# Causal mask of the second score pass: minimum on VectorE instead of mask products on TensorE

## The chip, the cores and the metric

One core of a Trainium2 chip runs the whole program. The metric is the device time of one launch in microseconds; the time before is 2130.68 us, the median of 3 runs (2127.78 to 2131.8). The core has five engines: TensorE (PE, with its weight loads as PEld), VectorE (DVE), ScalarE (ACT), GpSimd (POOL) and SyncE (SP, here a queue that issues DMAs). Each works through its own instructions in order, and semaphores tie them together.

## The reference

16 sequences of 512 tokens with 256 features pass through a layer norm, and then through causal attention with 16 heads of 16 dimensions, a mixture of 32 experts (top 4 of each token) and a shared expert; all are added to the input. The change touches the causal softmax:

```python
q, k = _rope(q, k)
scale = 1.0 / np.sqrt(Dh)
scores = jnp.einsum('bqhd,bkhd->bhqk', q, k) * scale
causal = jnp.triu(jnp.ones((S, S), dtype=bool), k=1)
scores = jnp.where(causal, -jnp.inf, scores)
attn = jax.nn.softmax(scores, axis=-1)
out = jnp.einsum('bhqk,bkhd->bqhd', attn, v).reshape(B, S, H * Dh)
return out @ Wo.T
x = x + _L0_attn_ref(xn, ...) + _L0_ffn_ref(xn, ...)   # xn = layernorm(x)
```

## The kernel before

Phase A goes over the 16 sequences, one a pass: layer norm, rotary q and k, attention, shared expert, router, and the scattering of token rows into regions by expert. The later phases run the experts on blocks of 128 rows and add up the results. Only phase A is touched.

The 16 heads are worked in 4 groups of 4 (`g`). A group has two score passes. The first, `s1`, computes scores with queries as rows, in 6 units: TensorE fills a unit of PSUM (`ps_u`, two units of two banks, taken in turn by `s1` and `s2`), adds the mask on the diagonal block as a product of the bfloat16 identity with `mask_qk` (L978), and VectorE reduces it to negated row maxima (`neg`, L720). `negsplit` splits the maxima into two parts (L731, L732), `negT` transposes them on TensorE (L988), ScalarE copies them and SyncE stores them as extra rows of `q_st`. The second pass, `s2`, computes scores with keys as rows, so that the maximum is already subtracted, in 5 units: L1005 makes the scores and L1016 adds `mask_kq` (zeros and -1e30) to the diagonal blocks of all four heads' key tiles as a product with the identity, two matmuls a unit. ScalarE takes the exponential of 1024 columns into `probs` (L597; the trace names the first of its two buffers after `we_d`, in which it lies). `av` multiplies by the values in four steps, one for each key tile `kt` (L1033); `kt` 0 reads units 0 and 1, `kt` 1 and 3 read units 2 and 3, `kt` 2 reads unit 4. `avT` (L741 to L754) transposes and normalises on VectorE.

The order of all steps is written out by hand in one list, `ORDER` (L80 to L97). `run` (L333) walks it for every engine, and each engine issues the part of a step that is its own, so the list is the order on every engine at once. Steps of the next sequence's front (`lnA` to `lnC`, `xT`, `qk`, `vr`, `part0`, `stack`, `route`, `rank`) are mixed in; the last pass leaves them out. `route` (L767 to L792) is VectorE's top-4 choice; `qk` multiplies by the rotary tables on VectorE (L687 to L690), and GpSimd adds and splits the result (L483, L487). Before the change `av(g, 0)` waits until all 5 exponentials of its group are done (`S["probs"]`).

Of the kernel before, what the change touches and what calls it, by code (L numbers as in the profile page):

```python
# [30 lines left out]
ALU = mybir.AluOpType  # L31
# [3 lines left out]
P = 128  # L35
BATCH, SEQ, D = 16, 512, 256
NT = SEQ // P
KC = D // P
NH, DH = 16, 16
NG, GH = 4, 4  # L40
# [9 lines left out]
HALF = 64  # L50
NCH = 2 * KC
SCALE = DH ** -0.5
NEG = -1e30
ROW = D + 2
REGION = TOKENS - P
RB = REGION // P
# [11 lines left out]
NU2 = len(S2_PIECES)  # L68


def hold(eng, passed):
# [9 lines left out]
    ("rankC",), ("gate", 0), ("placeV",), ("copy", 0), ("scat", 0), ("s1", 0, 0), ("gth", 0), ("up", 0), ("s1", 0, 1),  # L81
    ("copy", 1), ("scat", 1), ("s1", 0, 2), ("gate", 1), ("s1", 0, 3), ("s1", 0, 4), ("gth", 1), ("up", 1), ("lnA",),
    ("gate", 2), ("s1", 0, 5), ("negsplit", 0), ("gth", 2), ("s1", 1, 0), ("up", 2), ("s1", 1, 1), ("copy", 2),
    ("ent2",), ("negT", 0), ("scat", 2), ("copy", 3), ("scat", 3), ("gate", 3), ("lnB",), ("lnC",), ("gth", 3), ("up", 3), ("s2", 0, 0), ("s2", 0, 1), ("s2", 0, 2), ("s1", 1, 2), ("xT", 0),
# [10 lines left out]
    ("exps",), ("stack", 1), ("down", 0), ("down", 1), ("rankA",), ("av", 3, 0), ("av", 3, 1), ("av", 3, 2),  # L95
    ("av", 3, 3), ("avT", 3), ("rankB",), ("down", 2), ("down", 3), ("oproj", 0), ("oproj", 1),
]  # L97

# [95 lines left out]
def phase_a(nc, sb_, sem, ident, identb, iota_e, counts, we_gu, we_d, ps_g, ps_u, ps_av, x, wqkvr, wgu_e, wd_e, wo, wgu_s, wd_s, bias,  # L194
            rope_cos, rope_sin, values, sum_dram):
    stack = ExitStack()
    with stack:
# [65 lines left out]
        q_st = sb("q_st", [P, NH // 2, SEQ], F32R)  # L263
# [59 lines left out]
        def done(name, b, k):  # L323

            return b * TIMES[name] + k + 1
# [108 lines left out]
        def _(pool):  # L434
            made = [0]

            def const(ins):

                made[0] += 1
                ins.then_inc(consts, 1)  # L440
                pool.wait_ge(consts, made[0])

            def zeros_kept(value, base, mult, step):

                const(pool.memset(tri_f[:], 0.0))
                const(pool.affine_select(out=tri_f[:], in_=tri_f[:], compare_op=ALU.is_ge, fill=value, base=base,
                                         pattern=[[step, P]], channel_multiplier=mult))

# [17 lines left out]
                            allow_small_or_imprecise_dtypes=True))  # L466
            zeros_kept(NEG, 0, 1, -1)
            const(pool.tensor_copy(mask_qk[:], tri_f[:]))
            zeros_kept(NEG, 0, -1, 1)
            const(pool.tensor_copy(mask_kq[:], tri_f[:]))  # L470
            zeros_kept(1.0, 0, 1, -1)
            const(pool.tensor_copy(before[:], tri_f[:]))
# [164 lines left out]
        def _(dve):  # L637
# [73 lines left out]
            def s1(b, step, env):  # L711
# [4 lines left out]
                if u == 0:  # L716
# [4 lines left out]
                                        ps[:, :, 0:nk * n].rearrange("p a (k n) -> p a k n", n=n), AX.X, ALU.max,  # L721
                                        negate=True).then_inc(S["row_max"], 1)

            def negsplit(b, step, env):
# [161 lines left out]
            def loaded(b, step, env):  # L886
                if step[1] == 0:
                    dve.wait_ge(w_front, 16 * 3)
                else:
# [4 lines left out]
            run(dve, {"lnA": ln_a, "lnB": ln_b, "lnC": ln_c, "qk": qkv, "gth": gated, "up": hidden, "s1": s1, "negsplit": negsplit,  # L894
                      "avT": avT, "oproj": oproj, "route": route, "rankA": rank_a, "rankB": rank_b, "rankC": rank_c,
                      "ent2": ent2, "fill_rows": fill_rows, "loaded": loaded})
            back.closed()
# [2 lines left out]
        def _(pe_):  # L900
# [92 lines left out]
            def s2(b, step, env):  # L993

                _, g, u = step
                ps = unit_of(step, env)
                if isinstance(b, int) and (b, g, u) == (0, 0, 0):
                    pe_.wait_ge(consts, N_CONSTS)
                if u == 0:
                    pe_.wait_ge(neg_rows[g % 2], 32 * (2 * b + g // 2 + 1))  # L1000
                for lo, kt, k in S2_PIECES[u]:
                    n, h = SEQ - kt * P, 2 * g + k
                    for a in range(2):
                        rows = slice(HALF * a, HALF * a + MROWS)
                        nc.tensor.matmul(ps[:, a, lo:lo + n], k_st[rows, h, kt * P:(kt + 1) * P],  # L1005
                                         q_st[rows, h, kt * P:SEQ], start=(lo == 0), stop=False, skip_group_check=True)
                for a in range(2):
                    if u < 2:
                        dst, rhs = ps[:, a, 0:P], mask_kq[:]
                    else:  # L1010
                        if u < 4:
                            dst = ps[:, a, :].rearrange("p (k n) -> p k n", n=P)[:, 0:NT:3, :]
                        else:
                            dst = ps[:, a, :].rearrange("p (k n) -> p k n", n=2 * P)[:, :, 0:P]
                        rhs = mask_kq[:].rearrange("p (o n) -> p o n", o=1).broadcast_to([P, 2, P])
                    ins = nc.tensor.matmul(dst, identb[:], rhs, start=False, stop=True, skip_group_check=True)  # L1016
                ins.then_inc(pe["s2"], 1)

            def av_(b, step, env):

                _, g, kt = step
                if kt == 0:
                    pe_.wait_ge(S["probs"], done("probs", b, NU2 * g + NU2 - 1))
                    pe_.wait_ge(av_out, NG * b + g)
                    if g == 0:
                        pe_.wait_ge(v_placed, b + 1)
# [476 lines left out]
```

## Time and profile before

| | before |
|---|---|
| median of 3 runs | 2130.68 us |
| profiled execution, its own time | 2136.27 us |
| its span, first to last instruction | 2134.2 us |
| mean granted TensorE clock | 0.913 |
| TensorE busy | 1829.7 us (86%) |
| VectorE busy | 1385.9 us (65%) |
| ScalarE busy | 802.7 us (38%) |
| GpSimd busy | 738.5 us (35%) |

Phase A ends near 1485 us, the experts near 2000, and the rest is the final addition, bound by transfers. Busy time of matmuls is modelled, since they overlap; the distance between the starts of two of them is the better price. PEclk is the clock that TensorE was granted, as a share of 2.4 GHz; 0.50 is 1.2 GHz.

### The profile page before, as it was taken

What the parts mean: (1) busy time and instruction counts of PE and PEld (TensorE: products, weight loads), DVE (VectorE), ACT (ScalarE), POOL (GpSimd) and SP (SyncE); (2) the same over time, 40 slices, a digit from 0 to 9 for tenths busy, and PEclk for the clock granted to TensorE, in tenths of its full rate; (3) what the DMA queues carried; (4) which work ended last, traced back from release to release, by engine and by line L of the source; (5) the groups of instructions that cost most, each with busy time, mean ns of one, the idle gap of its engine ahead of it and who ended that gap; (6) DMA issues with size and microseconds to landing.
All of it is one profiled execution on the core that took longest, in us unless ns stands there. A gap on an engine that the chain in (4) does not pass through costs nothing. (4 is left out here: it accounts for less than half of the span.)

```text
span 2134.2 us, 40313 instructions
## 1 busy us (share of the span) xinstructions
PE 1829.7 (86%) x10417; PEld 1098.2 (51%) x10418; DVE 1385.9 (65%) x3467; ACT 802.7 (38%) x1667; POOL 738.5 (35%) x736
## 2 busy tenths in 40 slices
PE   5899999999999999998999899978899999999400
PEld 2444554545545455454554445534688888888300
DVE  5667667676586766867667676652566666666487
ACT  2334334343343433434334343422344444444200
POOL 5313314133141331413314133162355555555300
PEclk8998999889898899999999999976899999999755
DMA  6261642616426064261642616457455555555399
GB/s 134 59 110 31 119 56 73 109 33 116 54 76 109 27 122 50 80 109 32 117 54 76 109 33 117 56 156 234 127 173 170 171 171 172 167 172 174 119 349 327
DMA packets 168041, 253.02 MB, mean 119 GB/s; under 512 B 24757, under 2 KB 116798, under 8 KB 168000
## 3 DMA queue, kind: packets, MB, share of 16 engines
q1 hardware_dynamic: 118528, 159.91, 36.2%
q0 software_dynamic: 27648, 71.65, 9.4%
q10 hardware_dynamic: 21824, 20.98, 3.1%
q8 instruction: 18, 0.29, 0.1%
q14 instruction: 23, 0.19, 0.0%
HBM read 112.54 MB, written 92.70 MB: 96 GB/s over the span
## 5 line engine op out<-in xcount | busy, mean ns | idle before, releaser
L497 POOL DMA_INDIRECT values<-we_gu,slot x256 | 249.1, 973 | 762.3 <-ACT we_gu L577 547.9
L720 DVE TENSOR_REDUCE neg<-ps_u 128x2 f32<-128x768 f32 (+3 forms) x384 | 391.7, 1043 | 174.5 <-PE ps_u L978 170.3
L1241 POOL DMA_INDIRECT y_dram<-yb_all,xg x288 | 283.4, 984 | 226.7 <-issue 165.8
L958 PE MATMUL ps_g<-we_gu 128*128 128x512 f32 x512 | 248.8, 620 | 0.4
L974 PE MATMUL ps_u<-k_st,q_st 48*128 48x128 f32 (+3 forms) x1024 | 188.2, 405 | 58.7 <-DVE neg L720 38.8
L597 ACT ACTIVATE we_d<-ps_u 128x1024 f32<-128x1024 f32 x160 | 161.5, 1022 | 166.6 <-PE ps_u L1016 158.1
L597 ACT ACTIVATE probs<-ps_u 128x1024 f32<-128x1024 f32 x160 | 158.8, 1021 | 160.7 <-PE ps_u L1016 160.6
L1005 PE MATMUL ps_u<-q_st,k_st 50*128 50x512 f32 (+3 forms) x1024 | 173.4, 398 | 44.2 <-DVE neg L720 13.6
L974 PEld LDWEIGHTS ps_u<-k_st,q_st 48*128 48x128 f32 x1024 | 89.2, 191 | 199.2 <-issue 74.4
L1293 PE MATMUL ps_u<-we_d,h_t 128*128 x576 | 173.6, 383 | 0.0
L569 ACT ACTIVATE we_gu<-ps_g 128x512 f32<-128x512 f32 x64 | 38.2, 597 | 331.1 <-PE ps_g L958 331.1
L1384 DVE TENSOR_SCALAR wh<-xg 128x1 f32<-128x1 f32 x288 | 44.3, 154 | 174.7 <-ACT tnh L1188 155.6
L1005 PEld LDWEIGHTS ps_u<-q_st,k_st 50*128 50x128 f32 x1024 | 89.8, 203 | 127.9 <-ACT probs L597 38.0
L1279 PE MATMUL ps_g<-we_gu,x_t 128*128 x576 | 150.6, 384 | 3.8 <-issue 3.8
L1279 PE MATMUL ps_av<-we_gu,x_t 128*128 x576 | 149.9, 383 | 1.6 <-issue 1.6
L483 POOL TENSOR_TENSOR we_d<-we_d 128x512 f32<-128x512 f32 x64 | 81.2, 1269 | 176.3 <-DVE we_d L690 173.4
L958 PEld LDWEIGHTS ps_g<-we_gu 128*128 128x128 f32 x512 | 94.6, 198 | 85.4 <-issue 78.4
L1377 DVE COPY x_t<-ps_g 128x256 f32<-128x256 f32 x288 | 120.5, 418 | 11.6 <-PE ps_g L1268 9.7
L978 PE MATMUL ps_u<-mask_qk,identb 128*128 128x128 bf16 (+1 forms) x768 | 126.6, 248 | 0.0
L1045 PE MATMUL ps_u<-w_d,hid 128*128 128x256 f32 x512 | 122.5, 394 | 1.2
L1202 ACT ACTIVATE yb_all<-ps_u 128x256 f32<-128x256 f32 x288 | 110.6, 384 | 31.0 <-PE ps_u L1293 4.7
L939 PE MATMUL ps_g<-we_gu 128*128 128x512 f32 x256 | 121.7, 598 | 0.0
(177 smaller groups left out, 2958.0 us busy)
## 6 DMA issues: line engine op xcount, KB each, us to landing
xg<-values SPq DMA_DIRECT2D x288, 129.0 KB, 2.1
ys<-y_dram SPq DMA_DIRECT2D x64, 512.0 KB, 5.4
q_st<-we_gu SPq DMA_DIRECT2D x192, 128.0 KB, 6.9
k_st<-we_gu SPq DMA_DIRECT2D x192, 128.0 KB, 9.3
we_gu<-x SPq DMA_DIRECT2D x16, 512.0 KB, 10.0
xres<-x SPq DMA_DIRECT2D x16, 512.0 KB, 8.9
sum_dram<-osum SPq DMA_DIRECT2D x16, 512.0 KB, 8.1
we_gu<-wgu_e ACTq DMA_DIRECT2D x16, 512.0 KB, 5.4
```

What stands on the lines that cost most here:

```text
L497: pool.indirect_dma_start(values[:, :], bass.IndirectOffsetOnAxis(ap=slot[:, k:k + 1], axis=0), xs[:, t % 2, j, :], None).then_inc(scatter ...
L597: nc.scalar.activation(probs[g % 2][:, u, :], ps_u[env[1][step][0]][:, :, :].rearrange("p a n -> p (a n)"), ACT.Exp, scale=SCALE).then_inc ...
L720: nc.vector.tensor_reduce(neg[:, g % 2, i, :, k0:k0 + nk], ps[:, :, 0:nk * n].rearrange("p a (k n) -> p a k n", n=n), AX.X, ALU.max, negat ...
L939: ins = nc.tensor.matmul(ps[:, :], w_qkvr[:, c, lo:lo + P], xn_t[:, c, :], start=(c == 0), stop=(c == KC - 1))
L958: ins = nc.tensor.matmul(ps[:, :], w_gu[:, c, lo:lo + P], xn_t[:, c, :], start=(c == 0), stop=(c == KC - 1))
L974: nc.tensor.matmul(ps[:, a, k * n:(k + 1) * n], q_st[rows, h, i * P:(i + 1) * P], k_st[rows, h, 0:n], start=(k == 0), stop=False, skip_gro ...
L978: ins = nc.tensor.matmul(dst, identb[:], mask_qk[:].rearrange("p (o n) -> p o n", o=1).broadcast_to([P, nk, P]), start=False, stop=True, s ...
L1005: nc.tensor.matmul(ps[:, a, lo:lo + n], k_st[rows, h, kt * P:(kt + 1) * P], q_st[rows, h, kt * P:SEQ], start=(lo == 0), stop=False, skip_g ...
L1045: nc.tensor.matmul(ps[:, t // 2, (t % 2) * D:(t % 2 + 1) * D], hid[:, m, t * P:(t + 1) * P], w_d[:, m, :], start=(t % 2 == 0 and m == 0), ...
L1241: pool.indirect_dma_start(y_dram[:, :], bass.IndirectOffsetOnAxis(ap=ent[k][:, 0:1], axis=0), yb[k][:, :], None, bounds_check=TOKENS * TOP ...
L1279: ins = nc.tensor.matmul(ps_gu[s][:, 0:2 * HE], x_t[s][:, c * P:(c + 1) * P], w_gu[:, bass.ds(e, 1), c, :], start=(c == 0), stop=(c == KC ...
L1293: nc.tensor.matmul(ps_y[s][:, 0:D], h_t[s][:], w_d[:, bass.ds(e, 1), :], start=True, stop=True).then_inc(y_ps, 1)
```

## The change

TensorE's second pass no longer adds the mask; the scores above the diagonal stay as they are and go through the exponential. VectorE then takes the minimum of the diagonal blocks of `probs` and a triangle that holds 0 where the key lies after the query and 1e38 elsewhere, in place. A new step `mask` does this in three operations a head group: units 0 and 1 (4 blocks of 128 columns), units 2 and 3 (8 blocks), unit 4 (4 blocks). Each waits for its exponentials, and `av(g, kt)` for `kt` 0, 1 and 2 waits for the operations counted by the semaphore `masked`, in place of the wait for all exponentials. Twelve `mask` steps are put into `ORDER`. GpSimd builds the new triangle with as many instructions as the old.

```diff
-NEG = -1e30
+NEG, KEEP = -1e30, 1e38
...
+... ("s2", 0, 2), ("mask", 0, 0), ("s1", 1, 2), ("xT", 0),
...
+    ("s1", 1, 5), ("negsplit", 1), ("part0", 0), ("s2", 0, 4), ("mask", 0, 1), ("qk", 1), ("negT", 1), ("s1", 2, 0),
+    ("s1", 2, 1), ("av", 0, 0), ("mask", 0, 2), ("av", 0, 1), ("part0", 1), ("s1", 2, 2), ("s2", 1, 0), ("av", 0, 2), ("av", 0, 3),
     ("s1", 2, 3), ("s1", 2, 4), ("s1", 2, 5), ("avT", 0), ("qk", 2), ("s2", 1, 1),
+    ("s2", 1, 2), ("mask", 1, 0), ("negsplit", 2), ("s2", 1, 3), ("part0", 2), ("qk", 3), ("s2", 1, 4), ("mask", 1, 1), ("negT", 2),
+    ("vr", 2), ("s1", 3, 0), ("s1", 3, 1), ("part0", 3), ("av", 1, 0), ("mask", 1, 2), ("av", 1, 1), ("av", 1, 2),
     ("av", 1, 3), ("s1", 3, 2), ("s2", 2, 0), ("s1", 3, 3), ("s1", 3, 4), ("s2", 2, 1),
+    ("avT", 1), ("s2", 2, 2), ("mask", 2, 0), ("s2", 2, 3), ("vr", 3), ("s1", 3, 5), ("negsplit", 3), ("route",),
+    ("s2", 2, 4), ("mask", 2, 1), ("negT", 3), ("av", 2, 0), ("mask", 2, 2), ("av", 2, 1), ("av", 2, 2), ("av", 2, 3), ("s2", 3, 0),
+    ("s2", 3, 1), ("avT", 2), ("stack", 0), ("s2", 3, 2), ("mask", 3, 0), ("s2", 3, 3), ("rank",), ("s2", 3, 4), ("mask", 3, 1),
+    ("exps",), ("stack", 1), ("down", 0), ("down", 1), ("rankA",), ("av", 3, 0), ("mask", 3, 2), ("av", 3, 1), ("av", 3, 2),
...
-            zeros_kept(NEG, 0, -1, 1)
+            zeros_kept(0.0, 0, -1, 1, KEEP)
...
+            def mask(b, step, env):
+                _, g, i = step
+                u0, nu = ((0, 2), (2, 2), (4, 1))[i]
+                dve.wait_ge(S["probs"], done("probs", b, NU2 * g + u0 + nu - 1))
+                at = probs[g % 2][:, u0:u0 + nu, :].rearrange("p u n -> p (u n)")
...
+                nc.vector.tensor_tensor(diag, diag, upper, ALU.min).then_inc(masked, 1)
...
-                                         q_st[rows, h, kt * P:SEQ], start=(lo == 0), stop=False, skip_group_check=True)
-                for a in range(2):
...
-                    ins = nc.tensor.matmul(dst, identb[:], rhs, start=False, stop=True, skip_group_check=True)
+                                               q_st[rows, h, kt * P:SEQ], start=True, stop=True, skip_group_check=True)
...
                 _, g, kt = step
+                if kt < 3:
+                    pe_.wait_ge(masked, 3 * (NG * b + g) + kt + 1)
                 if kt == 0:
-                    pe_.wait_ge(S["probs"], done("probs", b, NU2 * g + NU2 - 1))
```

## Rows read from the trace of the kernel before

**Rows 1.** The page: span, and part 1, busy time of each engine
```profile
span 2134.2 us, 40313 instructions
...
PE 1829.7 (86%) x10417; PEld 1098.2 (51%) x10418; DVE 1385.9 (65%) x3467; ACT 802.7 (38%) x1667; POOL 738.5 (35%) x736
```

**Rows 2.** Windows: length, busy PE, PEld, DVE, ACT, POOL, then PEclk, DMA share, GB/s
```profile
499.00:589.00 90.00, 85.42 (x497) 43.99 (x496) 61.99 (x133) 36.16 (x52) 25.75 (x25) 0.92 0.43 78
```

**Rows 3.** Osum's line: count, duration min/median/max, first and last start
```profile
L762 DVE TENSOR_TENSOR osum<-ps_u,xres x32: 691/692/693, 137.7 to 1485.3; 128x512 f32<-128x512 f32 x32
```

**Rows 4.** Groups by line and form: busy us, mean ns; the second pass's mask products
```profile
L1016 PE MATMUL ps_u<-mask_kq,identb 128*128 128x256 bf16 x384 | 84.1, 305 | 0.0
...
L1016 PE MATMUL ps_u<-mask_kq,identb 128*128 128x128 bf16 x256 | 37.3, 228 | 0.0
```

**Rows 5.** Timeline of PE: start us, us, engine, line, count [idle before]; second-pass units
```profile
515.33 0.28 PE L1016 MATMUL ps_u<-mask_kq,identb 128*128 128x128 bf16 x2
515.55 0.51 PE L1005 MATMUL ps_u<-q_st,k_st 50*128 50x512 f32 x2
...
526.54 0.39 PE L1016 MATMUL ps_u<-mask_kq,identb 128*128 128x256 bf16 x2
526.77 1.88 PE L939 MATMUL ps_g<-we_gu 128*128 128x512 f32 x4
```

**Rows 6.** Groups by line and form: VectorE additions of two float32 operands in SBUF
```profile
L1453 DVE TENSOR_TENSOR red<-ys 128x512 f32<-128x512 f32 x64 | 44.2, 690 | 28.3 <-DMA ys<-y_dram 27.1
...
L1455 DVE TENSOR_TENSOR red<-red 128x256 f32<-128x256 f32 x64 | 27.2, 425 | 2.2
```

**Rows 7.** Single lines: duration ns min/median/max; negsplit's second half and GpSimd's rotary addition
```profile
L732 DVE TENSOR_TENSOR neg_p<-neg,neg_p x64: 175/177/1265, 65.4 to 1457.9; 128x16 fp32r<-128x16 f32 x64
...
L483 POOL TENSOR_TENSOR we_d<-we_d x64: 1258/1268/1310, 20.8 to 1346.0; 128x512 f32<-128x512 f32 x64
```

**Rows 8.** Timeline of DVE, groups 0 and 1 of one pass
```profile
533.14 0.96 DVE L720 TENSOR_REDUCE neg<-ps_u 128x2 f32<-128x768 f32 x1 [0.47 <-PE ps_u L978]
535.28 3.22 DVE L720 TENSOR_REDUCE neg<-ps_u 128x2 f32<-128x768 f32 x3 [1.18 <-PE ps_u L978]
538.42 0.71 DVE L741 STREAM_TRANSPOSE av<-ps_av 128x512 f32<-128x512 f32 x1
...
542.16 1.26 DVE L732 TENSOR_TENSOR neg_p<-neg,neg_p 128x16 fp32r<-128x16 f32 x1
...
545.83 1.98 DVE L720 TENSOR_REDUCE neg<-ps_u 128x4 f32<-128x512 f32 x2 [0.38 <-PE ps_u L978]
549.48 0.96 DVE L720 TENSOR_REDUCE neg<-ps_u 128x2 f32<-128x768 f32 x1 [1.66 <-PE ps_u L978]
```

**Rows 9.** Timeline of PE, group 1's av products and the step after
```profile
546.48 2.36 PE L1033 MATMUL ps_av<-probs,v_pad 128*32 128x512 f32 x32
548.77 0.45 PE L974 MATMUL ps_u<-k_st,q_st 48*128 48x384 f32 x2
```

**Rows 10.** Timeline of PE: maxima's transposes, group 2's av products, s2(3,0)
```profile
560.74 0.58 PE L988 MATMUL ps_g<-ident_r,neg_p 128*8 128x128 f32 x4 [0.56 <-DVE neg_p L732]
561.29 4.50 PE L1033 MATMUL ps_av<-we_d,v_pad 128*32 128x512 f32 x32
565.72 0.79 PE L1005 MATMUL ps_u<-q_st,k_st 50*128 50x512 f32 x2
```

**Rows 11.** Timeline of DVE: first and last operation of route
```profile
560.59 0.29 DVE L770 TENSOR_TENSOR lg<-logits,bias_bc 128x128 f32<-128x128 f32 x1
...
564.61 0.18 DVE L792 TENSOR_TENSOR base<-counts,region 128x32 f32<-128x32 f32 x1
```

**Rows 12.** Timeline of ACT: group 3's five exponentials
```profile
566.78 4.91 ACT L597 ACTIVATE probs<-ps_u 128x1024 f32<-128x1024 f32 x5 [4.83 <-PE ps_u L1016]
```

**Rows 13.** Windows of 5 us, columns as in rows 2
```profile
555.00:560.00 5.00, 5.00 (x20) 2.51 (x18) 1.45 (x2) 2.23 (x4) 0.00 (x0) 0.50 0.00 0
...
565.00:570.00 5.00, 4.45 (x42) 2.34 (x36) 1.40 (x3) 3.21 (x4) 0.00 (x0) 0.85 1.00 141
```

More of the change, by code:

```diff
@@ L83 @@
     ("gate", 2), ("s1", 0, 5), ("negsplit", 0), ("gth", 2), ("s1", 1, 0), ("up", 2), ("s1", 1, 1), ("copy", 2),
-    ("ent2",), ("negT", 0), ("scat", 2), ("copy", 3), ("scat", 3), ("gate", 3), ("lnB",), ("lnC",), ("gth", 3), ("up", 3), ("s2", 0, 0), ("s2", 0, 1), ("s2", 0, 2), ("s1", 1, 2), ("xT", 0),
+    ("ent2",), ("negT", 0), ("scat", 2), ("copy", 3), ("scat", 3), ("gate", 3), ("lnB",), ("lnC",), ("gth", 3), ("up", 3), ("s2", 0, 0), ("s2", 0, 1), ("s2", 0, 2), ("mask", 0, 0), ("s1", 1, 2), ("xT", 0),
     ("xT", 1), ("xT", 2), ("s1", 1, 3), ("xT", 3), ("s1", 1, 4), ("s2", 0, 3), ("vr", 0), ("qk", 0), ("vr", 1),
[2 rows of a table removed]
[2 rows of a table added]
     ("s1", 2, 3), ("s1", 2, 4), ("s1", 2, 5), ("avT", 0), ("qk", 2), ("s2", 1, 1),
[2 rows of a table removed]
[2 rows of a table added]
     ("av", 1, 3), ("s1", 3, 2), ("s2", 2, 0), ("s1", 3, 3), ("s1", 3, 4), ("s2", 2, 1),
[3 rows of a table removed]
-    ("exps",), ("stack", 1), ("down", 0), ("down", 1), ("rankA",), ("av", 3, 0), ("av", 3, 1), ("av", 3, 2),
[2 rows of a table added]
+    ("s2", 3, 1), ("avT", 2), ("stack", 0), ("s2", 3, 2), ("mask", 3, 0), ("s2", 3, 3), ("rank",), ("s2", 3, 4), ("mask", 3, 1),
+    ("exps",), ("stack", 1), ("down", 0), ("down", 1), ("rankA",), ("av", 3, 0), ("mask", 3, 2), ("av", 3, 1), ("av", 3, 2),
     ("av", 3, 3), ("avT", 3), ("rankB",), ("down", 2), ("down", 3), ("oproj", 0), ("oproj", 1),
@@ L310, in phase_a @@
         summed, part0_ready = sem("summed"), sem("part0_ready")
+        masked = sem("masked")
         passed_pool, passed_dve, passed_sp = sem("passed_pool"), sem("passed_dve"), sem("passed_sp")
@@ L441, in const, with zeros_kept @@
                 pool.wait_ge(consts, made[0])
-            def zeros_kept(value, base, mult, step):
-                const(pool.memset(tri_f[:], 0.0))
+            def zeros_kept(value, base, mult, step, kept=0.0):
+                const(pool.memset(tri_f[:], kept))
                 const(pool.affine_select(out=tri_f[:], in_=tri_f[:], compare_op=ALU.is_ge, fill=value, base=base,
@@ L722, in s1 @@
                                         negate=True).then_inc(S["row_max"], 1)
+            def mask(b, step, env):
[3 more added lines that the diff above has]
+                at = probs[g % 2][:, u0:u0 + nu, :].rearrange("p u n -> p (u n)")
+                if i == 0:
+                    diag = at.rearrange("p (w n) -> p w n", n=SEQ)[:, :, 0:P]
+                elif i == 1:
+                    diag = at.rearrange("p (w k n) -> p w k n", k=NT, n=P)[:, :, 0:NT:NT - 1, :]
+                else:
+                    diag = at.rearrange("p (w n) -> p w n", n=2 * P)[:, :, 0:P]
+                if i == 1:
+                    upper = mask_kq[:].rearrange("p (o k n) -> p o k n", o=1, k=1).broadcast_to([P, 4, 2, P])
+                else:
+                    upper = mask_kq[:].rearrange("p (o n) -> p o n", o=1).broadcast_to([P, 4, P])
+                nc.vector.tensor_tensor(diag, diag, upper, ALU.min).then_inc(masked, 1)
             def negsplit(b, step, env):
@@ L892, in loaded @@
                     nc.vector.tensor_scalar(region[:], iota_e[:], float(REGION), None, ALU.mult)
-            run(dve, {"lnA": ln_a, "lnB": ln_b, "lnC": ln_c, "qk": qkv, "gth": gated, "up": hidden, "s1": s1, "negsplit": negsplit,
+            run(dve, {"lnA": ln_a, "lnB": ln_b, "lnC": ln_c, "qk": qkv, "gth": gated, "up": hidden, "s1": s1, "mask": mask, "negsplit": negsplit,
                       "avT": avT, "oproj": oproj, "route": route, "rankA": rank_a, "rankB": rank_b, "rankC": rank_c,
@@ L1004, in s2 @@
                         rows = slice(HALF * a, HALF * a + MROWS)
-                        nc.tensor.matmul(ps[:, a, lo:lo + n], k_st[rows, h, kt * P:(kt + 1) * P],
-                                         q_st[rows, h, kt * P:SEQ], start=(lo == 0), stop=False, skip_group_check=True)
-                for a in range(2):
[L1008 to L1015, printed above, removed]
-                    ins = nc.tensor.matmul(dst, identb[:], rhs, start=False, stop=True, skip_group_check=True)
+                        ins = nc.tensor.matmul(ps[:, a, lo:lo + n], k_st[rows, h, kt * P:(kt + 1) * P],
+                                               q_st[rows, h, kt * P:SEQ], start=True, stop=True, skip_group_check=True)
                 ins.then_inc(pe["s2"], 1)
```

7 rows, old and new, of the table ORDER are left out of this document.

## The prediction

> **What bounds the kernel now.** I read the page's span and busy times first. TensorE is busy 86% of the span and VectorE 65% [rows 1], so the naive reading is that TensorE work is worth its full time and VectorE has room. That share is a mean over stages, so next comes one pass of the batch loop. The osum rows give its period: the first starts at 137.7 us and the last, the second of its pair some 1.6 us after the first, at 1485.3 us, so 15 periods are 1346 us and one is 89.7 us [rows 3]. In a stretch of 90 us TensorE is busy 85.4 and VectorE 62.0 us, with 28 us idle [rows 2]. What counts is where that idle time lies. Both engines take the steps in one common order, and the two score units of PSUM pass back and forth between TensorE, VectorE (first pass) and ScalarE (second pass), so a late VectorE operation stops TensorE one or two steps later. The timelines of both engines over one pass therefore carry the argument. Only the 16 passes of phase A are touched; the expert phase and the last one stay as they are.
>
> **What is removed.** The second pass drops ten mask products a head group, 640 in all: 384 of 256 columns and 256 of 128 [rows 4]. Their busy means, 305 and 228 ns, overlap each other. The price is the distance between starts: after the score products the mask pair starts at 515.33 and the next scores at 515.55; for the wide form it is 526.54 to 526.77 [rows 5]. That is 0.22 us a unit at the full clock, 1.1 us a head group, 4.4 us a pass, 70 us in 16 passes if all of it were on the path. It is also the most that can be gained.
>
> **What is added.** Three minima a head group on VectorE, over 4 x 128, 8 x 128 and 4 x 128 columns of float32 in SBUF, with the triangle as second SBUF operand. No such row exists before. The nearest are two-operand SBUF additions: 690 ns for 512 columns, 425 ns for 256 [rows 6]. The slope is (690 - 425)/256 = 1.035 ns a column, so 1024 columns cost 690 + 530 = 1220 ns. The triangle is bfloat16 and repeats along the row; nothing in the rows prices that, so the lower bound is half (two elements a step) and the upper one the float32 value plus a tenth for the stepped pattern. I take the float32 value, since two of the three tensors are of that type: 0.69 + 1.22 + 0.69 = 2.6 us a group, 10.4 us a pass, VectorE from 62 to 72 of 90 us. The Trainium skill, VectorE: DVE Perf Modes, section What auto-detection actually checks, gives the fast two-element mode only where every tensor is 16-bit; no row here shows a mixed case. By that page the half price falls away.
>
> **The port.** L732 is tiny, 177 ns at the median, yet up to 1265 ns, as long as GpSimd's tensor operation L483, 1268 ns [rows 7]. At 542.16 it takes 1.26 us, right when GpSimd adds the rotated halves [rows 8]. So a VectorE operation with two SBUF operands can wait a whole GpSimd one. Every minimum is of that kind: zero to 1.3 us for each that meets the rotary work. The Trainium skill, SBUF — State Buffer, section Who interferes with whom, calls it an exclusive lock in which the one that starts second blocks fully. By that rule GpSimd is blocked by a minimum too, so a minimum that starts first can also move the wait away from L732.
>
> **Group 0.** Its first minimum waits for exponentials that are done by then and comes between other work; it delays the reductions by 0.6 us, which the mask products saved in the same places pay for. The second and third (1.2 + 0.65 us) come ahead of reductions for which TensorE waits. VectorE's idle times there are 0.47 and 1.18 us [rows 8], but the third also holds av(0,2) itself. Between 0 (all absorbed) and 1.8 us (none), I take 0.9 us: VectorE reaches the transpose of group 0, now at 538.42, 0.9 us later.
>
> **Group 1.** From 538.42 VectorE works without a gap to 545.5, idles 0.38 us, reduces to 547.8, and idles 1.66 us before 549.48 [rows 8]. After the change this chain starts 0.9 us later and gets 0.65 us (before negsplit) and 1.2 us (before the two reductions), so the reductions end at 547.8 + 2.75 - 0.38 = 550.2. Then comes the third minimum: 550.8. L732 waits only because GpSimd starts 40 ns ahead of it; where the first minimum, coming between, changes who starts first, up to 1.1 us goes and it is 549.7. av(1,2) needs it. The group's av products now start at 546.48 and end at 548.77 [rows 9]; two thirds of that lies before av(1,2), which puts its start at about 548.05. It comes 1.65 to 2.75 us later: **+2.2 us**. The chain behind it (reduction, next scores, reduction) is paced by VectorE, so the shift is carried on whole.
>
> **Group 2.** This is the largest term. On VectorE, route stands between negsplit 3 and mask(2,1). It runs without a gap from 560.59 to 564.8 [rows 11], over 20 instructions. No step of TensorE waits for it before the rank product. In the new order av(2,1) waits for mask(2,1), queued behind it: done at 564.75 + 1.22 = 565.97. TensorE transposed the row maxima at 560.74, began av(2) at 561.29 and s2(3,0) at 565.72, all at the low clock [rows 10]. Now it does av(2,0), stops until 566.02, and av(2,1) to av(2,3) still need 1.4 us at the full clock (2.3 us for all four less 0.9 for the first, from group 1, which ran at full clock [rows 9]) or 2.75 us at the low one. s2(3,0) starts at 567.4 or 568.8, not 565.72: +1.7 or +3.1. In a pass whose clock was full, 2.65 us becomes 6.65: +4.0. **+3.3 us**, ends 1.7 and 5.4 (full before, low after).
>
> **Savings that stay.** Behind the VectorE-paced chain, s2(2,2) and s2(2,3) give back 0.22 us each, up to twice that at the low clock. In group 3 the five exponentials of 0.98 us follow each other and set the pace [rows 12], so only the first unit's 0.22 us remains: **-0.7 us**, ends -0.4 and -1.5. Group 3's minima stand in VectorE's idle time beside the down products, which cover 1.3 us of rankA and 0.65 us of minimum: nothing.
>
> **Clock.** The granted clock was 0.50 from 555 to 560 and 0.85 from 565 to 570 [rows 13], after the short waits around 550 and again full once TensorE had run without a gap from 561. The new stop ends at 566, so the low clock should last some microseconds longer, mostly under exponentials that pace anyway: +0.2 us net, with ends -1 (x arrives relatively earlier behind the stack transfers, where VectorE now waits for it) and +2.
>
> **Moved waits.** av(g,0) no longer waits for all five exponentials, which in these passes were done: nothing. GpSimd makes the same number of constants; no transfer is moved.
>
> **Sum.** 2.2 + 3.3 - 0.7 + 0.2 = 5.0 us a pass; 15 passes, 75 us. The last pass has no route, no rotary step: +1. The profiled execution took 2136.3 us (span 2134.2 and 2.1 around it), so it would take 2212; it stands 5.6 us above the median of the runs, 2130.7, which gives **2207 us**.
>
> **Rivals.**
> Faster: VectorE's 28 idle microseconds hide all minima and TensorE keeps its 1.1 us a group. 2131 - 70 = 2061 us, or 2075 with group 3 paced by ScalarE (0.9 us a pass less). For it: the busy shares. Against: route in front of mask(2,1). The point from which it decides: mask(2,1) done within about 1.4 us of the neg transposes; rows 10 and 11 say 5.3. Chance 0.09.
> Even: only group 2 stalls and groups 0, 1 and 3 keep 3.3 us: net zero a pass, 2131, up to 2160 where half of group 1's delay appears. For it: VectorE's gaps of 1.66 and 0.38 us. Chance 0.10, of which 0.04 lies within 0.2%.
> Half-priced minima: group 1 gives about +1.0 and group 2 +2.6, 3.1 us a pass in sum, 2178; in the range, part of the forecast's chance.
> Low clock: the stop keeps the clock low through down, av(3) and oproj, some 13 us of TensorE work at full clock. Half of it lost is +6 us a pass, 2207 + 90 = 2297. For it: in rows 13 the clock recovers only after gapless work, and the new stop is the longest in the pass. Against: the down products run gapless right behind. The Trainium skill, TensorE: Matmul & The Clock Gate, section HAM oscillation, tells of kernels that fall back to half clock at each wait. Chance 0.07 for over 2255.
>
> **How the numbers follow.** The ends of the terms taken all at once give 1.65 + 1.7 - 1.5 - 1 = 0.9 us and 2.75 + 5.4 - 0.4 + 2 = 9.8 us a pass; as they are independent, I go half the way to each: 2.9 and 7.4 us, 2175 and 2243. The open price of the minimum (2178, or a tenth more) and the port widen that to 2160 to 2255, which is the forecast: chance 0.74. Low clock 0.07, even 0.10, faster 0.09. To leave out no more than 2 in 10, the range reaches down to 2150, into the even case, and up to 2260. Some 0.2% is what a measurement of this kernel can tell from no change. Slower by over that: 0.74 + 0.07 + 0.05 = 0.86; same 0.04; faster 0.10.
>
> **What would show it.** After: TensorE idle before the av products (L1033's line) with VectorE's minimum as releaser, near 4 us once a pass (group 2) and 1 to 2 us once (group 1); the period at 94 to 95 us; minima of 0.69 and 1.22 us with a few of up to 2.5; VectorE busy by some 166 us more; the units of s2 0.43 us apart where nothing waits. Wrong if av(2,1) doesn't wait, if the minima cost half, or if the period falls.

## The result and the profile after

The changed kernel takes 2263.29 us (median of 8 runs, 2261.93 to 2264.86) against 2131.52 us before: ratio 1.062, 95% interval 1.0608 to 1.0632, slower by 132 us where 76 were forecast. The page of the changed kernel, its span and part 1:

```profile
span 2263.5 us, 39549 instructions
...
PE 1847.2 (82%) x9777; PEld 1103.2 (49%) x9778; DVE 1538.7 (68%) x3659; ACT 797.7 (35%) x1667; POOL 770.4 (34%) x736
```

Against [rows 1] the 640 matmuls are gone, and yet TensorE is busy for 17 us more. VectorE is busy 153 us more, not the 166 forecast, with 192 instructions more. The mean granted clock fell from 0.913 to 0.856. One pass in the windows view of the changed kernel (columns as in [rows 2]), and osum's line:

```profile
536.00:636.00 100.00, 87.65 (x456) 46.07 (x455) 71.33 (x143) 34.77 (x50) 27.77 (x24) 0.83 0.39 71
```

```profile
L781 DVE TENSOR_TENSOR osum<-ps_u,xres x32: 691/692/693, 147.0 to 1615.5; 128x512 f32<-128x512 f32 x32
```

From the first osum to the last it is 1468.5 us, not 1347.6 [rows 3], and the first one comes 9.3 us later. Behind the last one nothing changed (648.0 us, before 648.9). The whole loss is in phase A. The fifteen passes with a next sequence hold 132 us of it, 8.8 each; the last pass took 101.5 us, before 103.3.

**The minima.** Their price is the forecast one; the line's durations and who waits for it, in the changed kernel:

```profile
L741 DVE TENSOR_TENSOR we_d<-we_d,mask_kq x96: 649/689/1227, 74.4 to 1589.2; 128x512 f32<-128x512 f32 x64, 128x1024 f32<-128x1024 f32 x32
L741 DVE TENSOR_TENSOR probs<-probs,mask_kq x96: 681/693/1227, 101.5 to 1600.9; 128x512 f32<-128x512 f32 x64, 128x1024 f32<-128x1024 f32 x32
...
  PE ps_av L1043: 67.7, 45
```

The medians near 690 ns are those of the 512-column form, and 1227 ns is the 1024-column one: the bfloat16 triangle makes nothing cheaper. 45 times TensorE sits idle before an av product for a minimum, 67.7 us in all.

**Group 2.** TensorE's and VectorE's timelines of the changed kernel, at the place of [rows 10, 11]:

```profile
608.75 0.59 PE L1007 MATMUL ps_g<-ident_r,neg_p 128*8 128x128 f32 x4 [1.10 <-DVE neg_p L751]
609.27 1.94 PE L1043 MATMUL ps_av<-we_d,v_pad 128*32 128x512 f32 x8
614.21 2.79 PE L1043 MATMUL ps_av<-we_d,v_pad 128*32 128x384 f32 x24 [3.00 <-DVE we_d L741]
616.92 1.22 PE L1024 MATMUL ps_u<-q_st,k_st 50*128 50x512 f32 x4
```

```profile
608.60 0.29 DVE L789 TENSOR_TENSOR lg<-logits,bias_bc 128x128 f32<-128x128 f32 x1
...
612.62 0.19 DVE L811 TENSOR_TENSOR base<-counts,region 128x32 f32<-128x32 f32 x1
612.93 1.83 DVE L741 TENSOR_TENSOR we_d<-we_d,mask_kq 128x1024 f32<-128x1024 f32 x2
```

Route runs first, then the minimum, and av(2,1) stands still for 3.00 us. From the transposes to s2(3,0) it is 8.17 us, before 4.98 [rows 10]: +3.2 us. Over fourteen passes the mean is +3.9, since in seven of them TensorE did this stretch in 3.7 to 4.0 us before, at or near the full clock.

**Group 1.** TensorE's timeline:

```profile
594.17 1.71 PE L1043 MATMUL ps_av<-probs,v_pad 128*32 128x512 f32 x16
596.99 0.86 PE L1043 MATMUL ps_av<-probs,v_pad 128*32 128x256 f32 x16 [1.10 <-DVE probs L741]
597.77 0.44 PE L993 MATMUL ps_u<-k_st,q_st 48*128 48x384 f32 x2
```

av(1,2) waits 1.10 us, as described. The step behind starts 61.2 us after the pass's first osum (536.57), before 55.3 after that of its pass (493.48): +5.9 us, of which the stretch at group 0, below, already holds 3.4. The other 2.5 lie between negT(1) and this step, and every pass but the last has them (22.4 to 22.5 us, before 20.0 to 20.1).

**Group 0's front.** This the prediction doesn't have. TensorE, changed kernel, from s2(0,0) to s1(1,5):

```profile
557.70 0.73 PE L1024 MATMUL ps_u<-q_st,k_st 50*128 50x512 f32 x4
559.32 0.50 PE L1024 MATMUL ps_u<-q_st,k_st 50*128 50x384 f32 x4 [0.89 <-ACT we_d L598]
560.24 0.45 PE L993 MATMUL ps_u<-k_st,q_st 48*128 48x384 f32 x2 [0.42 <-ACT we_d L598]
...
565.53 2.29 PE L967 MATMUL ps_g<-we_gu 128*128 128x288 f32 x4
567.62 3.46 PE L958 MATMUL ps_g<-we_gu 128*128 128x512 f32 x4
570.91 1.13 PE L967 MATMUL ps_g<-we_gu 128*128 128x288 f32 x4
571.98 0.49 PE L993 MATMUL ps_u<-k_st,q_st 48*128 48x512 f32 x2
```

The same places in the kernel before:

```profile
516.73 0.50 PE L1005 MATMUL ps_u<-q_st,k_st 50*128 50x384 f32 x4 [0.46 <-ACT we_d L597]
...
521.70 1.14 PE L948 MATMUL ps_g<-we_gu 128*128 128x288 f32 x4
522.68 1.88 PE L939 MATMUL ps_g<-we_gu 128*128 128x512 f32 x4
524.39 1.13 PE L948 MATMUL ps_g<-we_gu 128*128 128x288 f32 x4
525.46 0.50 PE L974 MATMUL ps_u<-k_st,q_st 48*128 48x512 f32 x2
```

The columns that the mask products took are now waits for ScalarE's exponentials (0.89 and 0.42 us), so they bring next to nothing here. Behind them the clock falls. The windows of the changed kernel (PEclk is third from the end):

```profile
555.00:560.00 5.00, 3.93 (x15) 1.55 (x13) 4.55 (x20) 3.13 (x4) 1.94 (x2) 1.00 0.09 30
560.00:565.00 5.00, 4.76 (x22) 2.64 (x24) 4.11 (x8) 2.64 (x6) 3.87 (x4) 0.55 0.30 106
565.00:570.00 5.00, 5.00 (x11) 2.83 (x12) 1.14 (x1) 1.50 (x3) 1.96 (x3) 0.50 0.22 79
...
615.00:620.00 5.00, 4.19 (x34) 1.89 (x28) 1.67 (x4) 2.24 (x3) 0.00 (x0) 0.50 1.07 123
620.00:625.00 5.00, 5.00 (x24) 3.89 (x25) 3.29 (x9) 2.85 (x4) 0.00 (x0) 0.50 1.08 125
```

From 565 to 570 TensorE is busy without a gap at 1.2 GHz: the vr and qk products take 6.45 us, in the pass of before 3.76. This is not one pass's accident. From s1(1,2) to s1(1,5) the changed kernel takes 10.1 to 12.2 us in each of its first fifteen passes, and the kernel before takes 7.4 to 7.8 in fourteen of them. The second low stretch, known from [rows 13], now lasts into the first down products, which take 5.47 us and not 3.65:

```profile
621.69 5.54 PE L1055 MATMUL ps_u<-w_d,hid 128*128 128x256 f32 x16
627.16 2.36 PE L1043 MATMUL ps_av<-probs,v_pad 128*32 128x512 f32 x32
```

Before:

```profile
570.72 3.72 PE L1045 MATMUL ps_u<-w_d,hid 128*128 128x256 f32 x16
574.37 2.36 PE L1033 MATMUL ps_av<-probs,v_pad 128*32 128x512 f32 x32
```

### The profile page after: what moved, and what is told of

Read it like the earlier page. It is cut to its first block and busy times, and to the rows that moved or that the text cites. A ratio compares the mean times of both kernels' runs of the same rounds, so it can differ in the third digit from the quotient of the medians.

```text
span 2263.5 us, 39549 instructions
## 1 busy us (share of the span) xinstructions
PE 1847.2 (82%) x9777; PEld 1103.2 (49%) x9778; DVE 1538.7 (68%) x3659; ACT 797.7 (35%) x1667; POOL 770.4 (34%) x736
## 5 line engine op out<-in xcount | busy, mean ns | idle before, releaser
L977 PE MATMUL ps_g<-we_gu 128*128 128x512 f32 x512 | 244.6, 611 | 0.0
L993 PE MATMUL ps_u<-k_st,q_st 48*128 48x128 f32 (+3 forms) x1024 | 197.2, 423 | 52.9 <-DVE neg L721 26.8
L598 ACT ACTIVATE probs<-ps_u 128x1024 f32<-128x1024 f32 x160 | 154.9, 1024 | 208.8 <-PE ps_u L1024 208.7
L1024 PEld LDWEIGHTS ps_u<-q_st,k_st 50*128 50x128 f32 x1024 | 97.7, 229 | 162.5 <-ACT probs L598 61.2
L484 POOL TENSOR_TENSOR we_d<-we_d 128x512 f32<-128x512 f32 x64 | 100.6, 1572 | 221.0 <-DVE we_d L691 221.0
L1043 PE MATMUL ps_av<-we_d,v_pad 128*32 128x512 f32 (+3 forms) x1024 | 114.4, 581 | 51.3 <-DVE we_d L741 51.3
L1055 PE MATMUL ps_u<-w_d,hid 128*128 128x256 f32 x512 | 149.3, 456 | 2.8 <-ACT probs L598 2.4
L958 PE MATMUL ps_g<-we_gu 128*128 128x512 f32 x256 | 138.0, 665 | 0.0
L1055 PEld LDWEIGHTS ps_u<-w_d,hid 128*128 128x128 f32 x512 | 116.4, 233 | 29.8 <-ACT probs L598 6.5
```

The lines of the kernel that those rows point to most:

```text
L598: nc.scalar.activation(probs[g % 2][:, u, :], ps_u[env[1][step][0]][:, :, :].rearrange("p a n -> p (a n)"), ACT.Exp, scale=SCALE).then_inc ...
L958: ins = nc.tensor.matmul(ps[:, :], w_qkvr[:, c, lo:lo + P], xn_t[:, c, :], start=(c == 0), stop=(c == KC - 1))
L977: ins = nc.tensor.matmul(ps[:, :], w_gu[:, c, lo:lo + P], xn_t[:, c, :], start=(c == 0), stop=(c == KC - 1))
L993: nc.tensor.matmul(ps[:, a, k * n:(k + 1) * n], q_st[rows, h, i * P:(i + 1) * P], k_st[rows, h, 0:n], start=(k == 0), stop=False, skip_gro ...
L1024: ins = nc.tensor.matmul(ps[:, a, lo:lo + n], k_st[rows, h, kt * P:(kt + 1) * P], q_st[rows, h, kt * P:SEQ], start=True, stop=True, skip_g ...
L1055: nc.tensor.matmul(ps[:, t // 2, (t % 2) * D:(t % 2 + 1) * D], hid[:, m, t * P:(t + 1) * P], w_d[:, m, :], start=(t % 2 == 0 and m == 0), ...
```

## The experiments

They fall into three questions: what the missing products do, what the minima do, and which mix is best. Beside them the kernel before took 2129 to 2131 us.

The table gives for each run where a pass became longer or shorter against before. A stretch runs from the start of its first matmul on TensorE to the start of the next stretch's; each figure is the mean of passes 2 to 15, in us, from one profiled execution of each kernel. That of before was 5.6 us slower than its median, 0.4 a pass, so a difference of a few tenths in the sum says little. From av(3) to the next pass no run differs. The first stretch has a wait of its own: VectorE starts the next layer norm (L651, `lnA`) when the next `x` has landed, and TensorE then waits for the maxima behind it. The idle time ahead of that line, in us, and how often; first before, then the changed kernel:

```profile
L651 DVE BATCH_NORM_STATS2 stats<-we_gu x64: 406/409/430, 4.4 to 1307.9; 128x6 f32<-128x256 f32 x64
...
  DMA we_gu<-x: 29.7, 16
```

```profile
L652 DVE BATCH_NORM_STATS2 stats<-we_gu x64: 407/410/428, 4.3 to 1427.0; 128x6 f32<-128x256 f32 x64
...
  DMA we_gu<-x: 11.5, 2
```

In passes 2 to 15 TensorE stands idle for 1.2 us a pass in this stretch before the change and for nothing after it: the longer pass gives `x` the time to land.

| | s1(0,0) to s2(0,0): gate, up | s2(0,0) to negT(1): scores, vr, qk | negT(1) to s1(3,2): groups 0, 1 | s1(3,2) to negT(3): s2(2) | negT(3) to s2(3,0): av(2) | s2(3,0) to down: s2(3) | down(0), down(1) | sum |
|---|---|---|---|---|---|---|---|---|
| before | 19.5 | 13.9 | 20.1 | 11.3 | 4.3 | 4.9 | 3.7 | |
| changed | -1.5 | +2.9 | +2.4 | -0.5 | +3.9 | -0.2 | +1.8 | +8.8 |
| run 1 | -1.2 | +3.3 | -0.3 | -0.2 | +0.6 | -0.3 | +1.1 | +2.9 |
| run 2 | -1.5 | +0.7 | +2.4 | +0.5 | +3.9 | +0.8 | +0.7 | +7.4 |
| run 3 | +0.9 | +1.0 | +2.4 | -0.5 | 0.0 | -0.4 | +0.6 | +4.0 |
| run 4 | -1.5 | +2.9 | -0.3 | -0.4 | +2.8 | -0.2 | +1.7 | +4.9 |
| run 5 | -0.9 | +0.2 | -0.3 | -0.4 | +0.3 | -0.4 | +1.3 | -0.2 |
| run 6 | +0.8 | -0.1 | +0.1 | +0.4 | 0.0 | -0.2 | +0.4 | +1.4 |
| run 7 | -0.2 | +0.1 | +2.4 | -0.1 | +0.2 | -0.4 | +1.5 | +3.6 |
| run 8 | -0.2 | -0.2 | +1.6 | -0.4 | +0.1 | -0.4 | +1.5 | +1.9 |
| run 9 | +0.8 | -0.3 | -0.3 | -0.7 | +0.1 | -0.1 | -0.1 | -0.6 |
| run 10 | 0.0 | 0.0 | 0.0 | -0.6 | +0.3 | 0.0 | 0.0 | -0.4 |
| run 11 | -0.3 | +0.1 | 0.0 | -0.6 | +0.3 | -0.3 | +0.8 | 0.0 |
| run 12 | 0.0 | +0.2 | +2.4 | +0.2 | 0.0 | +0.2 | +0.2 | +3.2 |

**1. Only the products go.** Against before; no minima, waits as before:

```diff
...
-                for a in range(2):
-                    if u < 2:
-                        dst, rhs = ps[:, a, 0:P], mask_kq[:]
...
-                    ins = nc.tensor.matmul(dst, identb[:], rhs, start=False, stop=True, skip_group_check=True)
```

> The kernel before without the mask products of the second pass (L1016) and without any minimum: the scores above the diagonal are not masked in that pass. Everything else, order and waits, is as before. My theory (VectorE's queue and the stops it gives TensorE cost the time) expects that removal alone gains 1.1 us a head group less what ScalarE paces: 50 to 66 us, so 2065 to 2080 us, at a mean granted clock like before (0.91). The rival (fewer columns on TensorE let the clock drop, whatever VectorE does) expects a gain under 20 us, 2110 us or more, and a mean granted clock of 0.87 or less, near the 0.856 of the changed kernel.

Measured: 2171.33 us, ratio 1.0183 (1.0139 to 1.0227), mean clock 0.861. My theory fell and the rival stands: less work on TensorE alone costs 42 us. Its timeline shows the same picture without any minimum, and from s1(1,2) to s1(1,5) it takes 11.7 us or more in thirteen of the first fifteen passes:

```profile
530.02 0.51 PE L1005 MATMUL ps_u<-q_st,k_st 50*128 50x384 f32 x4 [0.89 <-ACT we_d L597]
530.93 0.44 PE L974 MATMUL ps_u<-k_st,q_st 48*128 48x384 f32 x2 [0.41 <-ACT we_d L597]
...
536.23 2.29 PE L948 MATMUL ps_g<-we_gu 128*128 128x288 f32 x4
538.30 3.47 PE L939 MATMUL ps_g<-we_gu 128*128 128x512 f32 x4
541.61 1.13 PE L948 MATMUL ps_g<-we_gu 128*128 128x288 f32 x4
```

**2. Products and minima together.** The changed kernel with mask products of the same columns:

```diff
...
+                    ins = nc.tensor.matmul(dst, mask_qk[:], rhs, start=False, stop=True, skip_group_check=True)
```

> The changed kernel with the mask products of the second pass put back (the transposed mask by the identity, same columns), so that both mask: only the addition of the minima and their waits stands against before. My theory expects the full cost of the minima: the 132 us of the change plus the gain that the first run shows, less what the stops already hide, 2290 to 2320 us, with the clock as low as after (0.85 to 0.87). The rival (the missing columns lower the clock) expects the clock back near 0.90 and the time under 2263 us, since the extra low-clock stretches go.

Measured: 2238.87 us, ratio 1.0505 (1.0472 to 1.0538), clock 0.884. Doing the mask twice is 24 us faster than doing it on VectorE alone. The rival is right again on the time; the clock came back a little less than it expected. The minima by themselves, on top of before, cost 110 us, of which the stretch with group 2's stop is over half (+3.9 of +7.4 a pass).

**3. Group 2's second and third minimum ahead of route.** Against the changed kernel, the parts of the lines that move:

```diff
-... ("negsplit", 3), ("route",),
-    ("s2", 2, 4), ("mask", 2, 1), ("negT", 3), ("av", 2, 0), ("mask", 2, 2), ("av", 2, 1), ...
+... ("negsplit", 3),
+    ("s2", 2, 4), ("mask", 2, 1), ("mask", 2, 2), ("route",), ("negT", 3), ("av", 2, 0), ("av", 2, 1), ...
```

> The changed kernel with s2(2,4), mask(2,1) and mask(2,2) moved ahead of route in the common order; nothing else. My theory expects TensorE's stop before av(2,1) to shrink from 3.0 us to near nothing: 3.2 us a pass, 48 us in 15 passes, and another 1 to 2 us a pass if the low clock in the down products came from that stop: 2190 to 2215 us. A rival by which the minima's length alone sets the loss expects less than 15 us: over 2248 us.

Measured: 2196.88 us, ratio 1.032 (1.0291 to 1.035), clock 0.888: 66 us come back, 4.4 a pass, as my theory expected. The whole stop is in it (3.9 us in the table), and 1.2 us less low clock in the down products. The rest nearly cancels: the vr and qk stretch gets 1.9 us back, and the stretch ahead of it takes 2.4 more, since VectorE waits for `x` again (TensorE idle 1.5 us a pass) and the clock falls behind that wait in seven of fourteen passes.

**4. Short minima.** The changed kernel with the same steps and waits, but 2 columns of each block (the triangle is mostly not applied):

```diff
...
+                if i == 1:
+                    diag, upper = diag[:, :, :, 0:2], upper[:, :, :, 0:2]
+                else:
+                    diag, upper = diag[:, :, 0:2], upper[:, :, 0:2]
```

> The changed kernel with each minimum cut to 2 columns of every block (8, 16 and 8 columns in place of 512, 1024 and 512), so most of the upper triangle is not masked; steps, order and waits stay. My theory expects the stop behind route to stay at 4.2 us less 1.1 (it is the queue position) and groups 0 and 1 to lose their delay: 2.5 to 3 us a pass less than the change, 2205 to 2225 us. If length alone counted, the time would be that of the first run, 2065 to 2080 us.

Measured: 2204.37 us, ratio 1.0364 (1.0329 to 1.04), clock 0.856. The length is worth 59 us. 33 us over the first run remain: 2.2 us a pass for operations that do next to nothing. The table places them: behind route, before av(2), run 4 takes 2.3 us more than run 1, while in groups 0 and 1 it takes no more (-0.3 in both). So at groups 0 and 1 the length of the minima counts, and in group 2 mostly their place.

**5. Products in group 0 alone, no minima.** Against before:

```diff
...
+                if g == 0:
+                    for a in range(2):
...
+                        ins = nc.tensor.matmul(dst, identb[:], rhs, start=False, stop=True, skip_group_check=True)
```

> The first run (no minima) with the mask products put back in head group 0 alone; groups 1 to 3 are not masked in the second pass. In the first run the clock fell a second time in each pass, around group 0's scores and the transposes, and the vr and qk products behind them ran at 1.2 GHz. Theory now: the products in group 0 keep TensorE busy enough there, that low stretch goes, and 2.5 to 4 us a pass come back: 2171 becomes 2110 to 2135 us, mean granted clock 0.90 or more. Rival (the loss lies in the other groups, or follows from any missing column): over 2150 us.

Measured: 2130.02 us, ratio 0.9997 (0.9984 to 1.0009), clock 0.893. A quarter of the products brings back the whole 41 us, as the theory had it. The windows of this run, at group 0:

```profile
515.00:520.00 5.00, 4.53 (x33) 2.60 (x34) 4.64 (x8) 3.14 (x6) 3.78 (x5) 1.00 0.29 106
520.00:525.00 5.00, 5.00 (x24) 2.85 (x23) 2.35 (x5) 1.92 (x5) 2.30 (x3) 1.00 0.22 79
```

The clock stays full where it had fallen, and from s1(1,2) to s1(1,5) fourteen of the first fifteen passes take 7.4 to 7.8 us again. The three quarters still missing gain nothing in sum, though nothing on VectorE was added. The table tells why: the saved columns are there, 0.3 to 0.4 us in each of three stretches, but the down products run at the low clock for longer (+1.3 us) and take them back.

**6. The same columns, but not as a mask.** Products ahead of each unit's scores, which overwrite them; no mask, no minima. Against before:

```diff
...
+                    nc.tensor.matmul(dst, identb[:], rhs, start=True, stop=True, skip_group_check=True)
                 for lo, kt, k in S2_PIECES[u]:
```

> The first run (no minima, second pass not masked) with products of the same columns issued ahead of each unit's scores, which overwrite them: TensorE's columns are those of before, the masking is not there and no engine waits differently. If what counts is TensorE's activity, the time is that of before within 15 us, 2115 to 2145, clock 0.90 or more. If it is the mask's place between scores and exponential that paces the pass, it stays near 2170 us.

Measured: 2149.93 us, ratio 1.0084 (1.0063 to 1.0104), clock 0.909. Products whose values are thrown away save 21 us against run 1, half of its loss; the other half stays, so neither of the two expectations is met in full. The vr and qk stretch is as short as before, but a low stretch now often lies ahead of it: eight gate and up products right ahead of s2(0,0) take 5.40 us, where the changed kernel took 3.70 for them at 554.07. From negT(0) to s2(0,0) it takes 5.3 to 6.0 us in eight of fifteen passes, and the kernel before takes over 5 in three.

```profile
515.22 0.51 PE L974 MATMUL ps_u<-k_st,q_st 48*128 48x256 f32 x4 [2.25 <-DVE neg L720]
...
516.33 5.40 PE L958 MATMUL ps_g<-we_gu 128*128 128x512 f32 x8
```

So the clock's mean alone doesn't tell the price; the work that the low stretch meets does. The first line shows what stands ahead of this low stretch: TensorE waits 2.25 us for VectorE, which waits for `x`. In passes 2 to 15 this run's clock falls there in seven, each time behind such a wait of 1.7 to 2.3 us; before, it falls in two, behind 2.1 and 2.3 us, and stays full behind two more waits of 2.1 and 2.2. So the wait goes with the fall and doesn't settle it alone.

**7. Order of run 3, products in group 0 besides the minima.**

```diff
+                if g == 0:
...
+                        ins = nc.tensor.matmul(dst, mask_qk[:], rhs, start=False, stop=True, skip_group_check=True)
```

> The kernel with group 2's minima ahead of route, with mask products kept in group 0 beside its minima; masks are complete. Theory: the low stretch at group 0 goes and gives 2 to 3.5 us a pass back, 2197 becomes 2145 to 2170 us. If columns missing elsewhere hold the clock low just as much, it stays over 2185 us.

Measured: 2179.53 us, ratio 1.0225 (1.0205 to 1.0245), clock 0.888 as in run 3. 17 us come back, less than the 41 of run 5 and less than I expected; the time lies between the two expectations. The first two stretches, ahead of group 0's scores and behind them, give back 1.9 us a pass, but the down products lose 0.9. In run 3 group 0's two waits (0.88 and 0.41 us) are there, but in the pass below the clock had been low just before (eight gate and up products: 5.40 us) and was full behind them. Its fifteen passes are of two kinds: in eight, negT(0) to s2(0,0) takes 5.8 to 6.4 us and s1(1,2) to s1(1,5) then 7.2 to 7.3; in seven they take 4.0 to 4.2 and then 10.6 to 11.9. The low stretch comes either ahead of the two waits, where TensorE had already stood 2.2 us or more for `x`, or behind them, so the two waits alone don't decide that the clock falls there.

Run 3's timeline:

```profile
534.01 5.40 PE L977 MATMUL ps_g<-we_gu 128*128 128x512 f32 x8
...
540.96 0.50 PE L1024 MATMUL ps_u<-q_st,k_st 50*128 50x384 f32 x4 [0.88 <-ACT we_d L598]
541.87 0.44 PE L993 MATMUL ps_u<-k_st,q_st 48*128 48x384 f32 x2 [0.41 <-ACT we_d L598]
...
546.34 1.88 PE L958 MATMUL ps_g<-we_gu 128*128 128x512 f32 x4
```

**8, 10, 11. Minima in some groups, products in the others,** group 2's ahead of route. Against the changed kernel:

```diff
...
+MINIMA = (1, 2, 3)
...
+                if g not in MINIMA:
+                    for a in range(2):
...
+                if g in MINIMA and kt < 3:
+                    pe_.wait_ge(masked, 3 * (len(MINIMA) * b + MINIMA.index(g)) + kt + 1)
```

> Group 0 masked by products alone as before, without minima; groups 1 to 3 by minima alone, group 2's ahead of route; masks are complete. Theory: as the run before it, and group 0's minima no longer delay the first reductions and av(0,2) (0.7 us a pass): 2130 to 2160 us. It beats the kernel before only if group 1's minima cost less than the columns they spare (1.1 us a pass), which rows of group 1 speak against.

Measured, groups 1 to 3: 2160.9 us, ratio 1.0142 (1.0122 to 1.0163), clock 0.892; a hair over what was expected.

> Minima in head group 2 alone, ahead of route, products in groups 0, 1 and 3; masks are complete. VectorE idles before s1(3,5), which hides the first minimum, and the other two only delay route, for which nothing waits soon. If queue position is what made group 2 expensive, the cost is near nothing and the gain at most the spared columns: 2118 to 2140 us. If a minimum costs its length wherever it stands: 2.6 us a pass, 2170 us.

Measured, group 2 alone: 2126.15 us, ratio 0.9982 (0.997 to 0.9994), clock 0.905. It is the one version with a complete mask that is faster than both kernels, by some 4 us, as little as a measurement can tell. Its gain stands where group 2's columns went, 0.6 us a pass between s1(3,2) and negT(3).

> As the run before it with group 3 by minima too. Group 3's minima stand in VectorE's idle time, ScalarE paces its scores, so columns spared there give 0.2 us a pass; but missing products could lengthen the low clock into the down products by 1 to 2 us a pass. So 2125 to 2160 us, and above the run before it if the clock theory holds.

Measured, groups 2 and 3: 2131.93 us, ratio 1.0008 (0.9995 to 1.0022), clock 0.895. Adding group 3 costs 6 us although its minima stand in VectorE's idle time: its scores get 0.3 us a pass shorter, and the down products behind them some 0.9 longer. Groups 1 to 3 against 2 and 3 cost 29 us, 1.9 a pass; 1.6 of it stand between negT(1) and s1(3,2), where group 1's minima are, and 0.7 in the down products.

**9. Products left out in groups 1 and 2 alone, no minima.** Against before:

```diff
...
+                if g in (0, 3):
+                    for a in range(2):
```

> The kernel before with the mask products of the second pass left out in head groups 1 and 2 alone, no minima; those groups are not masked in that pass. With groups 1 to 3 left out the time was that of before. If the missing products of group 3 lengthened the low stretch into the down products, keeping them gives 0.5 to 1.5 us a pass: 2108 to 2124 us. If every missing product is paid for by the clock or hidden behind VectorE's pace, it stays at 2125 to 2135.

Measured: 2125.93 us, ratio 0.9975 (0.9959 to 0.9991), clock 0.912. A gain of 5 us, less than the 6 to 22 that I expected: half of the products are worth 0.3 us a pass, a seventh of their 2.2 us. The down products take as long as before (-0.1 us), where they took 1.3 us more in run 5: keeping group 3's products keeps the clock full there. The columns spared in groups 1 and 2 show as 1.0 us a pass, and the first stretch takes 0.8 of it back: TensorE is idle 1.5 us a pass there and not 1.2, and the clock falls behind the wait for `x` in six of fourteen passes and not in two. Only with group 3's products in place (this run and run 10) is there any gain.

**12. Order of run 3 with all products.** The edit is that of run 3 and that of run 2 together.

> All minima with group 2's ahead of route, and all mask products kept: against before only the minima are added, against the second run only the place changes. If place and clock add up, 2239 less 66 is 2173 us, and it stands 15 to 30 us under the same order without products (2197). If the place was cheaper only because of the clock, it stays over 2200.

Measured: 2178.16 us, ratio 1.0228 (1.0203 to 1.0252), clock 0.909. Place (61 us against run 2) and products (19 us against run 3) add up as expected. The 49 us over before are what all the minima cost in this order when the clock is held up, and 2.4 of the 3.2 us a pass stand at groups 0 and 1.

## Why the prediction was wrong

**Confirmed.** The sign and the two stops. Group 2 was put at +3.3 us a pass and measured +3.2 in the pass shown and +3.9 in the mean, inside its ends; the rival by which VectorE's idle time hides all is out, as the order of the queue decided. For groups 0 and 1 together 2.2 us were put. The distance from negT(1) to s1(3,2) grew from 20.04 us (528.73 to 548.77) to 22.52 (575.25 to 597.77), 2.5 us. Run 1, where it shrank by 0.3, makes the minima's own price there 2.8. "Savings that stay: -0.7 us" came too: -0.5 up to negT(3) and -0.2 in group 3. The minimum's price, 0.69 and 1.22 us, is exact, and the half price is out. The port behaved as the Trainium skill, SBUF — State Buffer, section Who interferes with whom, has it, in both directions. In the changed kernel GpSimd's rotary addition, at most 1.31 us before, stretches to 2.19 where a minimum started just ahead of it, and negsplit's cast, at most 0.36 us before, stretches to 1.24 where the rotary addition did:

```profile
L484 POOL TENSOR_TENSOR we_d<-we_d x64: 1257/1277/2190, 21.0 to 1470.7; 128x512 f32<-128x512 f32 x64
...
L750 DVE CAST neg_p<-neg x64: 170/265/1245, 65.9 to 1587.8; 128x16 fp32r<-128x16 f32 x64
```

**The step that failed** is the term for the clock, "+0.2 us net, with ends -1 and +2". I let the clock be moved by the new stop alone, upward or downward around zero, and took the spared columns as something that could only help. The stretches that this term covers gave +3.2 us a pass: +2.9 in group 0's scores with the vr and qk products, +1.8 in the down products, and -1.5 ahead of them. The last is the term's own lower end: x arrives earlier against the pass, and the wait for it is gone. Run 1 gives the same three without any minimum or new stop: +3.3, +1.1 and -1.2, also +3.2. It costs 42 us, +2.8 a pass, where the prediction's savings and clock together say -0.5. The larger part lies in group 0's front, a stretch for which I had written that the products saved there pay for the minimum. They pay next to nothing: there the exponentials pace the scores, so a unit without its mask waits 0.89 us where it had waited 0.46, and the clock falls behind it, ahead of 3.8 us of gapless matmul work. Run 5 shows that these are the products that matter there. The Trainium skill, TensorE: Matmul & The Clock Gate, section A second HAM failure mode: psum-queue depth-cycling, tells of short idle times between matmul groups that make the clock swing while the median matmul runs at full clock. The trace agrees in so far as no wait at that place reaches 1 us and the clock still falls; but run 3 has the same waits with the full clock behind them. I had cited that page only for the one long stop. What besides these waits decides where the low stretch lies stays open.

**What of the sum.** Forecast 5.0 us a pass, measured 8.8. Term by term, forecast and then measured: groups 0 and 1 +2.2 and +2.4, group 2 +3.3 and +3.9, savings -0.7 and -0.7, clock +0.2 and +3.2. The clock term holds 3.0 of the 3.8 us that are missing, group 2 another 0.6. In group 2 more passes of before had the full clock than I took: their own time there was 4.3 us in the mean, not 5.0. The 89.7 us that the prediction read as one period are a mean of fourteen of 88.8 and a last one of 103.3, which changes nothing in the sum.

**The rival of the low clock** was given 7 in 100, with the long stop as its cause and the down, av(3) and oproj products as its place. The place is partly right: the first down products ran at 1.2 GHz, av(3) and what follows did not (2.36 us for its 32 products, as in group 1 before). The stop's share in that is what run 3 got back in the down products, 1.2 of 1.8 us a pass. But run 1, without the stop, has 1.1 there, so the two causes overlap and don't simply add. The larger part of the clock's loss, in the vr and qk products, came from the missing products, and it had no rival of its own.

## What to carry to other kernels

Spared matmul columns are worth something only where TensorE's own work paces the stretch: look for what ends the next wait there before counting them, and where another engine paces, ask whether the clock will be low on the gapless work behind it. A step that feeds a waiting engine must not queue behind one for which nobody waits: moving two minima ahead of route was worth 66 us. When a part of the work is to move to another engine, leave it out first, without the replacement; that one run gives the gain that a free replacement would have, and here it was a loss of 42 us.

## What the runs showed that was not expected

Less work on TensorE made the kernel slower by 1.8% with nothing put in its place. Products of a quarter of that size, in group 0, some 12 us of each pass, brought it all back, and products whose result is overwritten brought back half. The mean granted clock is a poor measure of the price: run 5 ran at 0.893 and before at 0.913 in the same time, run 6 at 0.909 in 19 us more, so what the low stretches meet counts for more than how long they are.
